# Back rows of a dense graph layer: a 32-bit merge replaced by three bf16 pieces

### What does this kernel compute?

```python
loops = jnp.arange(n_nodes, dtype=edge_index.dtype)
ei = jnp.concatenate([edge_index, jnp.stack([loops, loops])], axis=1)
col, row = (ei[0], ei[1])
ew = _inv_sqrt(out_deg)[row] * w * _inv_sqrt(in_deg)[col]
mf = (x @ W_f.T)[row] * ew[:, None]
y_forward = jax.ops.segment_sum(mf, col, num_segments=n_nodes)
mb = (x @ W_b.T)[col] * ew[:, None]
y_backward = jax.ops.segment_sum(mb, row, num_segments=n_nodes)
y = jnp.concatenate([y_forward, y_backward], axis=-1) + bias_param
```

### Which lines change?

The sum of the three pieces is now written to a single float32 buffer with a semaphore of its own, then split into three bf16 pieces by four VectorE instructions that wait for one another: copy to bf16, subtract, copy to bf16, subtract. The merge one-hot becomes bf16, and the merge makes three accumulating bf16 products for each of its two halves in place of one float32 product. The back products now wait for the sum, the merge for the last piece.

```diff
--- before.py
+++ after.py
@@ -1578,7 +1578,9 @@
     ae = k.sem("unit_pair_copied")
     te = k.sem("blocks_turned")
     yb = k.sem("back_rows_ready")
-    yr = k.sem("back_rows_summed")
+    yd = k.sem("back_rows_summed")
+    sy = k.sem("back_rows_splitting")
+    yr = k.sem("back_rows_split")
     mg = k.sem("back_rows_merged")
     md = k.sem("back_rows_added")
     yf = k.sem("front_chunk_ready")
@@ -1592,8 +1594,9 @@
         ol = k.sb(ctx, "onehot_low", [P, SLOTS, PAIRS, P, HITS], BF16)
         oj = k.sb(ctx, "onehot_high", [P, SLOTS, PAIRS, NT, HITS], BF16)
         zfv = k.sb(ctx, "front_rows", [P, SLOTS, 3 * P], BF16)
-        mrg = k.sb(ctx, "merge_onehot", [P, 2, 2 * P])
-        ybv = k.sb(ctx, "back_rows", [P, 2, P])
+        mrg = k.sb(ctx, "merge_onehot", [P, 2, 2 * P], BF16)
+        ybv = k.sb(ctx, "back_rows", [P, P])
+        yb3 = k.sb(ctx, "back_row_pieces", [P, 2, 3, P], BF16)
         io_b = k.sb(ctx, "dense_iota_bf", [P, P, HITS], BF16)
         i2_i = k.sb(ctx, "iota_wide_int", [P, 2 * P], I32)
         i2 = k.sb(ctx, "iota_wide", [P, 2 * P])
@@ -1695,8 +1698,16 @@
                 dve.wait_ge(yb, q)
                 until(dve, mg, q - 2)
                 dve.tensor_scalar(mrg[:, n, :], i2[:, :], C.vlocal[:, bass.ds(q - 1, 1)], None, ALU.is_equal)
-                dve.tensor_reduce(ybv[:, n, :], py[:, 0:3 * P].rearrange("p (s f) -> p f s", s=3), AX.X,
-                                  ALU.add).then_inc(yr, 1)
+                dve.tensor_reduce(ybv[:, :], py[:, 0:3 * P].rearrange("p (s f) -> p f s", s=3), AX.X,
+                                  ALU.add).then_inc(yd, 1)
+                dve.wait_ge(yd, q)
+                dve.tensor_copy(yb3[:, n, 0, :], ybv[:, :]).then_inc(sy, 1)
+                dve.wait_ge(sy, q * 3 - 2)
+                dve.tensor_tensor(ybv[:, :], ybv[:, :], yb3[:, n, 0, :], ALU.subtract).then_inc(sy, 1)
+                dve.wait_ge(sy, q * 3 - 1)
+                dve.tensor_copy(yb3[:, n, 1, :], ybv[:, :]).then_inc(sy, 1)
+                dve.wait_ge(sy, q * 3)
+                dve.tensor_tensor(yb3[:, n, 2, :], ybv[:, :], yb3[:, n, 1, :], ALU.subtract).then_inc(yr, 1)
 
             def add_back(q, k):
                 w = dve.value_load(C.swin[0:1, bass.ds(q - 2, 1)], min_val=0, max_val=NT - 1)
@@ -1756,7 +1767,7 @@
             def back(q, k, g):
                 if g == 0:
                     pe.wait_ge(ae, q * NC)
-                    until(pe, yr, q - 1)
+                    until(pe, yd, q - 1)
                 for n in range(GROUP):
                     h = g * GROUP + n
                     last = pe.matmul(py[:, 0:3 * P], AT[:, (k - 1) % 2, h, :], zb3[:, h, :, :].rearrange("p s f -> p (s f)"),
@@ -1768,8 +1779,9 @@
                 pe.wait_ge(yr, q - 1)
                 until(pe, md, q - 2)
                 for w in range(2):
-                    last = pe.matmul(pm[:, w * P:(w + 1) * P], mrg[:, k % 2, w * P:(w + 1) * P], ybv[:, k % 2, :],
-                                     start=True, stop=True)
+                    for m in range(3):
+                        last = pe.matmul(pm[:, w * P:(w + 1) * P], mrg[:, k % 2, w * P:(w + 1) * P], yb3[:, k % 2, m, :],
+                                         start=m == 0, stop=m == 2)
                 last.then_inc(mg, 1)
 
             def front(q, r, k, c):
```

### What does the profiler show before the change?

One profiled execution on the slowest core, in us unless ns is written; L12 is line 12 of the kernel. 1 busy time (PEld: TensorE's weight loads), 2 busy tenths in 40 slices (PEclk: granted clock), 3 DMA queues, 4 the chain that ended last, 5 costly groups with the idle time before them and its releaser, 6 DMA issues. The chain is left out here.

```text
span 5592.3 us, 87089 instructions
## 1 busy us (share of the span) xinstructions
PE 4188.2 (75%) x27330; PEld 3027.6 (54%) x27331; DVE 3438.9 (61%) x7230; ACT 1654.9 (30%) x2860; POOL 2202.4 (39%) x2208
## 2 busy tenths in 40 slices
PE   1664777777777777774699951799999999869992
PEld 0452555555555555553588841466656666457772
DVE  4964666666666666668811147888888888751115
ACT  0122333333333333331222243333333333131111
POOL 1605777777777777771044414000000000202220
PEclk9996777877777777776699976899999999959996
DMA  4456666666666666662066642445454545423332
GB/s 104 98 196 184 168 168 168 168 168 167 168 168 168 168 168 167 168 162 78 33 205 209 208 155 69 87 81 91 80 88 78 91 78 90 96 78 107 117 114 99
DMA packets 963006, 734.94 MB, mean 131 GB/s; under 512 B 719230, under 2 KB 848182, under 8 KB 960727
## 3 DMA queue, kind: packets, MB, share of 16 engines
q1 hardware_dynamic: 858631, 441.86, 30.3%
q0 software_dynamic: 104144, 289.95, 18.9%
HBM read 484.24 MB, written 93.26 MB: 103 GB/s over the span
## 5 line engine op out<-in xcount | busy, mean ns | idle before, releaser
L1102 POOL DMA_INDIRECT gat_rows<-h_rows,gat_sources x1664 | 1577.0, 948 | 509.1 <-issue 485.6
L1340 PE MATMUL gat_sum_ps<-gat_rows,gat_onehot 128*128 128x265 f32 x3328 | 1166.0, 509 | 4.6 <-DVE gat_rows L1232 3.3
L1340 PEld LDWEIGHTS gat_sum_ps<-gat_rows,gat_onehot 128*128 128x128 f32 x3328 | 791.1, 250 | 192.3 <-issue 5.2
L1737 ACT CAST gnn_z<-build_ps 128x392 bf16<-128x392 f32 x992 | 473.6, 486 | 853.8 <-PE build_ps L1752 848.5
L1679 DVE TENSOR_TENSOR onehot_low<-dense_codes,dense_iota_bf 128x2048 bf16<-128x2048 bf16 x496 | 603.6, 1217 | 2.6 <-PE build_ps L1752 2.6
L1762 PE MATMUL back_ps<-zb_pieces,gnn_z 128*128 128x384 bf16 x3038 | 565.1, 326 | 0.0
L1784 PE MATMUL front_ps<-x_res_wide,front_rows 128*128 128x448 bf16 x2604 | 562.5, 353 | 0.0
L1658 POOL DMA_INDIRECT front_rows<-zf_piece_rows,vrow_nodes x62 | 64.1, 1034 | 1235.4 <-PE front_ps L1784 1225.3
L1752 PEld LDWEIGHTS build_ps<-onehot_high,onehot_low 128*128 128x128 bf16 x7936 | 339.5, 98 | 313.5 <-issue 147.3
L1232 DVE TENSOR_TENSOR gat_rows<-gat_rows,gat_numerators_ps 128x1024 f32<-128x1024 f32 x416 | 502.0, 1207 | 0.0
L1752 PE MATMUL build_ps<-onehot_high,onehot_low 128*128 128x49 bf16 x7936 | 363.6, 188 | 173.9 <-DVE onehot_high L1679 143.9
(11 more groups left out here) (361 smaller groups left out, 5383.6 us busy)
## 6 DMA issues: line engine op xcount, KB each, us to landing
moe_w<-in_L_ffn_W SPq DMA_DIRECT2D x112, 512.0 KB
gat_targets<-gat_step_targets SPq DMA_DIRECT2D x104, 512.0 KB
moe_w<-in_L_ffn_w SPq DMA_DIRECT2D x32, 1024.0 KB
gat_rows<-h_rows,gat_sources POOLq DMA_INDIRECT x1664
moe_taken<-moe_rows_out SPq DMA_DIRECT2D x21, 896.0 KB, 11.0
moe_rows_out<-gat_slot_zeros SPq DMA_DIRECT2D x36, 512.0 KB
gat_flags<-gat_tile_flags SPq DMA_DIRECT2D x104, 128.0 KB
normal_rows<-moe_xn_all SPq DMA_DIRECT2D x14, 896.0 KB, 4.1
```

The source lines that it names most:

```text
L1102: pool.indirect_dma_start(out=g[:, b, t, :], out_offset=None, in_=T.h[:, :], in_offset=bass.IndirectOffsetOnAxis(ap=idx[:, b, t:t + 1], ax ...
L1340: last = pe.matmul(po[:, s % BANKS, 0:W], o[:, b, s * SUB + t, :], g[:, b, s * SUB + t, :], start=t == 0, stop=t == SUB - 1)
L1737: nc.scalar.copy(AT[:, k % 2, :, CHUNK * c:CHUNK * (c + 1)], pb[:, c % 2, 0:CHUNK * NT].rearrange("p (u h) -> p h u", u=CHUNK)).then_inc(a ...
```

### How long did it take before?

| | |
|---|---|
| time, median of 3 runs | 5600.86 us (5597.58 to 5602.84) |
| profiled execution: its time, its span | 5594.09 us, 5592.3 us |
| busy over the span: TensorE, VectorE, ScalarE | 4188.2 us (75%), 3438.9 us (61%), 1654.9 us (30%) |
| 3560 to 4000 us (dense layer), TensorE busy | 417.81 of 440 us, granted clock 1.00 |
| the same stretch, VectorE busy | 380.04 us |
| the same stretch, ScalarE busy | 158.31 us |

### What was predicted before the run?

TensorE bounds the dense layer, except at each superstep's merge, where it waits for VectorE. Net 1.18 - 0.1 - 0.13 = 0.95 us per superstep, times 62 = 59 us, on 5600.9; predicted 5658 us, range 5643 to 5675.

### Faster or slower?

New time over old: 1.0265, so slower.

The changed kernel takes 5746.98 us (median of 8 runs, 5744.08 to 5753.16) against 5598.28 us for the kernel before in the same comparison: a ratio of 1.0265, interval 1.0254 to 1.0276, or 148.7 us more.

The account below looks back on a forecast made before the run.

Parts of the forecast that it names:

- What bounds the stretch: From the last front chunk's add to the merge: serial chain through VectorE, TensorE idle 0.82 us; anything inserted counts in full.
- The length of the chain: Between reduce and merge: four dependent VectorE operations, 2 x 0.30 + 2 x 0.22 + 4 x 0.035 = 1.18 us per superstep.
- What is given back: Per superstep: bf16 one-hot ahead of the reduce saves 0.1 us, six bf16 merge products 0.1, perhaps 0.15 (0.13 in the net).
- nothing is lost behind the merge: Behind the merge: VectorE has 0.46 us of idle in every later chunk pair and catches up, so no added time.
- The other side of the bet: Rival: split runs in VectorE's idle time, only shorter one-hot and merge count, 14 us off, 5587 us; faster 3%.

### Why was the prediction right in direction and wrong in size?

**The main cause.** The dense layer runs in 62 supersteps of some 21 us, and once in each, at the merge (the product that places the summed back rows), TensorE waits for VectorE. The change makes that wait about 1.9 us instead of 0.8, and after it TensorE is granted half its clock for about 3.4 us. The longer wait costs 0.97 us per superstep (22.05 against 21.08 us, both at full clock), the lower clock another 1.64 us (23.69 against 22.05) in nearly every one. With the long superstep in the middle left aside, which both kernels have, the clock fell at 55 of the 62 merges of the changed kernel and at one of the kernel before, in the layer's first full superstep. By this estimate 62 x 0.97 = 60 us and 54 x 1.64 = 89 us make 149, against 148.7 us measured. With nine spare products put in ahead of the wait, so that TensorE idles there for 0.6 to 0.9 us only, and the change otherwise whole, the clock stayed at full and the kernel took 5658.13 against 5605.87 us, 52 us more instead of 149.

**What bounds the stretch: right.** The prediction read that TensorE has nothing left at the merge and waits for VectorE, which is itself tied to TensorE by its add of the last forward product, so that anything behind VectorE's reduce of the back rows adds to the superstep in full. The trace after shows it: the merge starts 1.22 us after the reduce ended, where it was 0.05.

**The length of the chain: right.** The forecast was 1.18 us for two casts, two subtractions and four hand-overs. The trace has 0.23, 0.29, 0.23 and 0.29 us, and with the hand-overs 1.17 us more between reduce and merge.

**What is given back: the sum was nearly right, the shares were not.** Forecast were 0.23 us per superstep; the chain's 1.17 less the 0.97 that the superstep grew leave 0.20. A bf16 one-hot was to save 0.1 us; its mean length is 443 ns in the dense layer after and was 443 ns before, so it saved nothing. The bf16 merge was to save 0.1 to 0.15 us. From its first weight load to the next group's it takes 0.30 us (4120.90 to 4121.20) instead of 0.44; from its first product to the next group's 0.35 (4120.90 to 4121.25) instead of 0.54. So it saved 0.14 to 0.19. With the added chain on VectorE but the float32 merge and one-hot kept, the kernel took 159.8 us more than before, so both together are worth roughly 11 us of the whole.

**The step that failed: "nothing is lost behind the merge".** Net 0.95 us per superstep was forecast and 0.97 is what the supersteps at full clock show. (62 x 0.95 on 5600.9 is 5660 us, not the 5658 stated; the 2 us decide nothing.) But the prediction priced all work behind the merge at the durations of before, and so took for granted that TensorE's clock would stay at 1.00 after a wait more than twice as long. It did not: seven back products took 2.42 us instead of 1.30, and the term put at nothing was 1.64 us per superstep. The range of 5643 to 5675 us had no room for that. The prediction read the wait that was already there only as proof that the path is exposed; it had also to ask what the engine's clock does after a longer one. The trace of the kernel before held the warning: in the layer's first full superstep TensorE waited 1.36 us at the merge, the mean clock of that superstep was 0.93, and it took 23.46 us instead of 21.1 to 21.4.

Nor was it the merge's form: the chain alone, ahead of the old float32 merge, brought the clock down in all 54 regular supersteps read. With only half of the chain, waits of 1.2 to 1.5 us, the clock fell in 32 of 54 and the kernel took 90.4 us more than before.

The Trainium skill bears on this: the page "TensorE: Matmul & The Clock Gate" says in Part 1 that a clock gate passes half or all of TensorE's clock pulses, by how busy the engine has been recently. The trace agrees with 0.52 and 1.00 in neighbouring stretches. The same page, in "HAM oscillation — how this bites in real kernels", prices such a fall at half of the time spent at the lower level. The trace agrees with that as well: a mean clock of 0.93 over 23.8 us is 0.07 x 23.8 = 1.67 us lost, against the 1.64 us by which such supersteps are longer.

**The other side of the bet.** The strongest rival was that the split runs in VectorE's idle time and TensorE never feels it. In the order given it was wrong, but its premise on VectorE holds: with the merge alone moved two chunks later on TensorE, behind work that does not need it, the clock stayed at full in all 54 regular supersteps, a superstep took 20.2 us and the kernel 5546.08 us, 59.8 us less than before. How much of this gain the same move would bring to the kernel without the change was not measured.

### What carries over to other kernels?

When a change lengthens a wait of TensorE, don't stop at the length: read the granted clock behind the wait, and hold two sums, one at full clock and one with the few microseconds behind the wait at half. Here the second term, 1.64 us, was larger than the first, 0.97. Look for a place in the trace of before where the wait is already longer than usual: it may show the second term before anything is built. And before shortening the chain that an engine waits for, look for independent work that can be issued ahead of the wait: moving one group of six products two chunks later turned 148.7 us more than before into 59.8 us less.

### What did the runs show of the hardware?

TensorE's clock fell around a wait at the merge (the idle time before its first weight load) of 1.8 to 2.1 us in 105 of 108 regular supersteps of two kernels, of 1.3 to 1.5 us in 32 of 42, of 1.23 us in none of 12, and of 0.6 to 0.9 us in none of 54. Between 1.3 and 1.5 us, supersteps with the same instructions and the same wait went either way; what tells them apart is left open here. The clock was mostly down while TensorE was busy, as in the superstep shown, and came back to 1.00 about 3.4 us later; in the run with the whole chain and the float32 merge it could fall already during the wait (0.66 in the stretch from 4097.00 to 4097.25 us, ahead of the merge at 4097.42). The price of a fall was the same after the long waits and the shorter ones, 1.64 and 1.63 us.

A one-hot of 128x256 written by VectorE in bf16 instead of float32 from a float32 source took no less time: 443 ns on average in both kernels.
